# Expert weights loaded during the last chunk of scans, and the last chunk's routing interleaved with the first expert tiles

**Profiler page.** One profiled execution on the slowest core, in us unless ns is written; L12 is line 12 of the kernel. 1 busy time (PEld: TensorE's weight loads), 2 busy tenths in 40 slices (PEclk: granted clock), 3 DMA queues, 4 the chain that ended last, 5 costly groups with the idle time before them and its releaser, 6 DMA issues. The chain is left out here.

```text
span 1791.6 us, 25375 instructions
## 1 busy us (share of the span) xinstructions
PE 1260.3 (70%) x5848; PEld 900.1 (50%) x5911; DVE 1449.0 (81%) x2776; ACT 864.4 (48%) x1722; POOL 1160.1 (65%) x790
## 2 busy tenths in 40 slices
PE   6556576657648567567665665653899999999894
PEld 2334344434435434444443454542677777777552
DVE  3999999999999999999999998963555555555576
ACT  4756566465655555646646554411333333333222
POOL 0645656569749848847956976844576555555786
PEclk8777788789779689778878957755999999999997
DMA  8012002113103202302301310229665555555665
GB/s 274 35 36 83 1 32 70 30 44 123 53 24 110 87 4 98 117 1 73 117 30 32 123 52 19 71 87 410 206 197 182 162 167 167 165 162 161 251 230 192
DMA packets 103881, 200.53 MB, mean 112 GB/s; under 512 B 16497, under 2 KB 63729, under 8 KB 102769
## 3 DMA queue, kind: packets, MB, share of 16 engines
q1 hardware_dynamic: 82768, 133.42, 24.1%
q0 software_dynamic: 21024, 66.09, 9.9%
HBM read 124.74 MB, written 74.71 MB: 111 GB/s over the span
## 5 line engine op out<-in xcount | busy, mean ns | idle before, releaser
L895 POOL TENSOR_TENSOR dbu<-dtu,bb 128x1024 f32<-128x1024 f32 x256 | 603.4, 2358 | 303.4 <-DVE hc L983 298.9
L974 DVE TENSOR_TENSOR_SCAN h<-da_ps,carry,dbu 128x512 f32<-128x512 f32 x512 | 626.9, 1265 | 31.5 <-ACT da_ps L819 24.1
L819 ACT ACTIVATE da_ps<-dt,a_neg 128x512 f32<-128x512 f32 x512 | 348.9, 682 | 332.1 <-DVE h L974 330.2
L722 PE MATMUL y_ps<-identity,hc 128*128 128x128 f32 x2048 | 346.5, 326 | 122.7 <-DVE hc L983 121.9
L1425 POOL DMA_INDIRECT results<-g,place x224 | 214.5, 958 | 183.2 <-issue 102.6
L722 PEld LDWEIGHTS y_ps<-identity,hc 128*128 128x128 f32 x2048 | 311.0, 172 | 38.1 <-issue 23.6
L983 DVE TENSOR_TENSOR hc<-h,cb_ps 128x1024 f32<-128x1024 f32 x256 | 307.3, 1200 | 5.3 <-PE cb_ps L711 2.0
L711 PE MATMUL cb_ps<-bc,sel 128*128 128x512 bf16 x194 | 90.5, 466 | 295.9 <-DVE hc L983 295.8
L711 PEld LDWEIGHTS cb_ps<-bc,sel 128*128 128x128 bf16 x256 | 26.2, 102 | 516.7 <-DVE hc L983 503.3
L1318 PE MATMUL ps<-wgu,gT 128*128 x896 | 233.8, 384 | 0.8 <-DVE gT L1578 0.8
L410 POOL DMA_INDIRECT expert_rows<-x,rows_at x192 | 193.7, 1009 | 60.3 <-issue 40.8
(11 more groups left out here) (197 smaller groups left out, 1790.3 us busy)
## 6 DMA issues: line engine op xcount, KB each, us to landing
xg<-expert_rows SPq DMA_DIRECT2D x224, 160.0 KB
bb<-b_rows SPq DMA_DIRECT2D x128, 256.0 KB, 3.3
wgu<-results SPq DMA_DIRECT2D x32, 768.0 KB, 4.4
wgu<-guT_d SPq DMA_DIRECT2D x8, 1024.0 KB, 23.1
expert_rows<-pads POOLq DMA_DIRECT2D x2, 2560.0 KB, 10.6
xT<-xT_d SPq DMA_DIRECT2D x8, 512.0 KB, 3.9
xr<-x_d SPq DMA_DIRECT2D x8, 512.0 KB, 5.0
x_rows<-x SPq DMA_DIRECT2D x8, 512.0 KB, 4.2
```

The lines of the kernel that those rows point to most:

```text
L722: mm = pe.matmul(y_ps[:, t, m * P:(m + 1) * P], hc[:, s % 2, m, t * P:(t + 1) * P], ident[:], is_transpose=True, start=(s % NST == 0 and m ...
L819: act.activation(da_ps[:, m, :], dt[:, par, mt, :], ACT.Exp, scale=a_neg[:, mt, n:n + 1]).then_inc(da_full, 1)
L895: pool.tensor_tensor(dbu[:, s % 2], dtu[:, MH * half:MH * (half + 1), :], bb[:, n, :].unsqueeze(1).to_broadcast([P, MH, CH]), ALU.mult).th ...
L974: ve.tensor_tensor_scan(h[:, s % HR, m, :], da_ps[:, m, :], dbu[:, s % 2, m, :], carry[:, n, m0 + m:m0 + m + 1], ALU.mult, ALU.add).then_i ...
```

**Timings so far.**

| | us |
|---|---|
| median time (three runs, 1794.05 to 1795.5) | 1794.2 |
| time of the profiled execution | 1793.41 |
| its span in the profile | 1791.6 |
| TensorE busy | 1260.3 (70%) |
| VectorE busy | 1449.0 (81%) |
| ScalarE busy | 864.4 (48%) |
| GpSimd busy | 1160.1 (65%) |

**Computes.**

```python
# x: 4096 x 256
xz = x @ W_in.T;  x_in, z = split(xz)
u = silu(causal_conv4(x_in) + b_conv)
dt = softplus(u @ W_dt.T + b_dt);  B = u @ W_B.T;  C = u @ W_C.T
h_t = exp(dt_t * A) * h_(t-1) + dt_t * B_t * u_t;  y_t = sum_n C_t[n] * h_t[n]     # A = -exp(A_log)
x1 = layernorm(x + (y * silu(z)) @ W_out.T)
p = softmax(x1 @ router_weight.T)              # 32 experts
idx = top6(p + e_score_bias);  w = p[idx] / max(sum(p[idx]), 1e-12)
routed = sum over idx of w * (silu(x1 @ gate_e.T) * (x1 @ up_e.T)) @ down_e.T
shared = (silu(x1 @ sg.T) * (x1 @ su.T)) @ sd.T
out = layernorm(x1 + routed + shared)
```

**Patch.**

- The gate and up weights of the experts (and the weights of the shared expert) get a room of their own in SBUF that they share with those scan buffers that fall free first; SyncE loads them in the last chunk of scans, once the last chunk's projections and half products no longer read those buffers. The down weights are loaded behind the scans, half by SyncE and half by ScalarE, and are waited for at tile 3.
- Table A's row is made between the second and third transposes of the last output projection, and the tiles begin behind the output projection.
- The rest of the last chunk (layer norm, transposes, router product, choice, places, counts, table B) is put between tiles 4 and 31, which are written out step by step (four groups of eight on every engine that takes part).
- The routing keeps the two px banks; the transposes of a tile's rows (tx) share two banks with the down products (td); tx waits for the weighting five tiles back, and td for the copy of tx.
- GpSimd does 16 of the last 48 scatters ahead of the tiles and one at every third tile thereafter; before, 28 and then one at every third tile.

```diff
 PROLOGUE = [("IN", m) for m in range(KI)] + [("BC", 0)] + [("DT", m) for m in range(KI)]
-EPILOGUE = ([("GT", m) for m in range(KI)] + [("OUT", 0), ("OUT", 1), ("ROW", 0)] + [("RX", 0), ("RX", 1), ("LG", 1), ("RK", 0)]
-            + [("TOTAL", 1)])
+EPILOGUE = ([("GT", 0), ("GT", 1), ("ROW", 0), ("GT", 2), ("GT", 3), ("OUT", 0), ("OUT", 1)]
+            + [("RX", 0), ("RX", 1), ("LG", 1), ("RK", 0), ("TOTAL", 1), ("ROW", 2)])
...
+IN_ROOM = (("w_dt", KI * DI), ("w_bc", KI * 4 * BC), ("scr", KI * CH), ("vb", KI * CH), ("xin", KI * (TAPS - 1 + CH)),
+           ("u", KI * CH), ("w_in", KD * 2 * DI), ("xT", 2 * KD * CH), ("dt0", KI * CH), ("dt1", KI * CH))
+EARLY_ROOM = sum(n for _, n in IN_ROOM)
+assert EARLY_ROOM - KI * CH >= E * KD * 2 * EI
...
+        self.sgu = sb("sgu", [P, 2, KD, 2 * EI])
+        self.sd = sb("sd", [P, 2, D])
+
+
+        self.early_room = sb("early_room", [P, EARLY_ROOM])
+        self.wgu = self.early_room[:, 0:E * KD * 2 * EI].rearrange("p (e k n) -> p e k n", e=E, k=KD)
+        self.s_gu = sem("gate_up_weights_landed")
+        self.s_shared = sem("shared_weights_landed")
...
     def vector_task(self, ve, u, q, qpar, i, part=None):
...
+            if part in (None, 0):
+                ve.wait_ge(self.exp_done, q + 1)
+                ve.sem_inc(self.seen, 1)
+                then(ve.tensor_reduce(rs[:], prob, AX.X, ALU.add), alone=True)
+                then(ve.reciprocal(rs[:], rs[:]))
+                then(ve.tensor_tensor(prob, prob, rows(rs[:]), ALU.mult))
+                then(ve.tensor_tensor(slots, prob, cols(self.bias[:]), ALU.add), alone=True)
+            if part in (None, 1):
...
+            if part in (None, 2):
...
+            if part in (None, 3):
...
-        w_in = sb("w_in", [P, KD, 2 * DI])
-        w_dt = sb("w_dt", [P, KI, DI])
-        w_bc = sb("w_bc", [P, KI, 4 * BC])
+        room = {}
+        for name, n in IN_ROOM:
+            room[name] = after.early_room[:, sum(len_ for _, len_ in IN_ROOM[:len(room)]):][:, 0:n]
...
             load_rows(NCH - 2)
+            sp.wait_ge(px_full[bank(("DT", KI - 1))], use_no(("DT", KI - 1), NCH - 2, (True, True, True)) + 1)
+            sp.wait_ge(conv_step, KI * (TAPS - 1) * NCH)
+            sp.wait_ge(head_done, NCH)
+            sp.wait_ge(dt_done, KI * NCH)
+            sp.wait_ge(dtu_done, 2 * NCH)
+            sp.wait_ge(scan_done, SW * MH * (NCH - 1))
+            sp.wait_ge(zg_done, TS * NCH)
+            for e in range(0, E, 4):
+                sp.dma_start(after.wgu[:, e:e + 4], A["guT"][:, e:e + 4]).then_inc(after.s_gu, 16)
+            sp.dma_start(after.sgu[:], A["sguT"].rearrange("h (k p) n -> p h k n", p=P)).then_inc(after.s_shared, 16)
+            sp.dma_start(after.sd[:], A["sdT"].rearrange("h p n -> p h n")).then_inc(after.s_shared, 16)
             after.store_rows(sp, NCH - 2, 0)
             load_rows(NCH - 1)
...
-        tx_ps = px[:, :, 0:D]
-        tg_ps, th_ps, td_ps = (ps[:, 2 * i:2 * i + 2, 0:(P if i == 1 else D)] for i in range(3))
+        tg_ps, th_ps, tx_ps = (ps[:, 2 * i:2 * i + 2, 0:(P if i == 1 else D)] for i in range(3))
+        td_ps = ps[:, 4:6, D:2 * D]
...
-        ROW_AT = 15
-        row_ps = ps[0:1, 2 + ROW_AT % 2, P:3 * P]
+        PE_AT = {6: ("RX", 0), 7: ("RX", 1), 9: ("LG", 1), 17: ("RK", 0), 20: ("TOTAL", 1), 30: ("ROW", 2)}
+        ACT_AT = {4: ("NORM", 0), 7: ("RX", 0), 8: ("RX", 1), 11: ("PROB", 0)}
+        VE_AT = {10: ("LG", 1), 13: ("CHOOSE", 0), 14: ("CHOOSE", 1), 15: ("CHOOSE", 2), 16: ("CHOOSE", 3),
+                 18: ("PLACE", 0), 21: ("COUNTS", 0), 22: ("TABLE", 0), 23: ("TABLE", 1), 24: ("TABLE", 2),
+                 25: ("TABLE", 3), 26: ("TABLE", 4), 27: ("TABLE", 5), 31: ("ROW", 2)}
+        PEELED = 4
...
-            for e in range(0, E, 4):
-                sp.dma_start(wgu[:, e:e + 4], A["guT"][:, e:e + 4]).then_inc(s_w, 16)
-                sp.dma_start(wd[:, e:e + 4], A["dT"][:, e:e + 4]).then_inc(s_w, 16)
-            after.store_rows(sp, last_q, last_par)
-
+            sp.dma_start(wd[:, 0:E // 2], A["dT"][:, 0:E // 2]).then_inc(s_w, 16)
...
-            for u in EPILOGUE:
+            def use(u):
                 if u[0] == "ROW":
                     pe.wait_ge(after.px_free[0], last_use(u))
-                    rows_of_table(px[0:1, 0, 0:2 * P], 1).then_inc(after.px_full[0], 1)
-                    continue
-                after.tensor_use(pe, u, last_q, last_par, last_use(u), transposes_of(u, "epilogue", None))
-            for v in (0, 1):
-                pe.wait_ge(after.px_free[v], last_use(("TOTAL", 1) if v else ("RK", 0)) + 1)
-            pe.wait_ge(s_c, 16 * NC)
+                    rows_of_table(px[0:1, 0, 0:2 * P], 1 + u[1] // 2).then_inc(after.px_full[0], 1)
+                else:
+                    after.tensor_use(pe, u, last_q, last_par, last_use(u), transposes_of(u, "epilogue", None))
+
+            for u in EPILOGUE[:EPILOGUE.index(("RX", 0))]:
+                use(u)
...
-            pe.wait_ge(s_w, 16 * 2 * (E // 4))
+            pe.wait_ge(after.s_gu, 16 * (E // 4))
...
+                    wait(pe, y_done, i - 4)
...
+                    if valid(i, 0):
+                        pe.wait_ge(xgT_done, i + 1)
+                    if isinstance(i, int) and i == 3:
+                        pe.wait_ge(s_w, 16 * 2)
+                    pe.matmul(td_ps[:, 1 - q, :], hT[:, q, :], wd[:, bass.ds(e, 1), :], start=True, stop=True).then_inc(td_full, 1)
+                if isinstance(i, int) and i in PE_AT:
+                    use(PE_AT[i])
+
+            pipeline(pe, step, between=lambda: pe.wait_ge(tab_back, 2))
             pe.wait_ge(y_done, NTILE)
+            pe.wait_ge(after.s_shared, 16 * 2)
+            for v, u in ((0, ("ROW", 2)), (1, ("TOTAL", 1))):
+                pe.wait_ge(after.px_free[v], last_use(u) + 1)
             transposed(0)
...
+            act.dma_start(wd[:, E // 2:], A["dT"][:, E // 2:]).then_inc(s_w, 16)
             for m in range(KI):
                 after.scalar_task(act, ("GT", m), last_q, last_par, last_use(("GT", m)))
-            after.scalar_task(act, ("NORM", 0), last_q, last_par, None)
-            for m in range(KD):
-                after.scalar_task(act, ("RX", m), last_q, last_par, last_use(("RX", m)))
-            after.scalar_task(act, ("PROB", 0), last_q, last_par, None)
...
+                if isinstance(i, int) and i in ACT_AT:
+                    u = ACT_AT[i]
+                    after.scalar_task(act, u, last_q, last_par, last_use(u) if u[0] == "RX" else None)
+                    if u[0] == "RX" and u[1] == KD - 1:
+                        after.store_rows(act, last_q, last_par)
...
-            LEAD, EVERY = 4, 3
-            for m in range(LEAD):
-                after.pool_task(pool, ("SCATTER", m), last_q, last_par)
+                scatter(m)
             def step(i, r):
-                if isinstance(i, int) and i % EVERY == EVERY - 1 and LEAD + i // EVERY < TS * TOPK:
-                    after.pool_task(pool, ("SCATTER", LEAD + i // EVERY), last_q, last_par)
+                if isinstance(i, int) and i % EVERY == EVERY - 1 and LEAD + i // EVERY < 2 * TS * TOPK:
+                    scatter(LEAD + i // EVERY)
...
-            pipeline(pool, step, peeled=8)
+            pipeline(pool, step, peeled=12)
...
+            row(0, 0, NA)
+            for m in range(2):
+                after.vector_task(ve, ("OUT", m), last_q, last_par, last_use(("OUT", m)))
+            after.vector_task(ve, ("STATS", 0), last_q, last_par, [last_use(("OUT", v)) for v in (0, 1)])
...
+            def last_chunk(kind, m):
+                if kind == "LG":
+                    after.vector_task(ve, (kind, m), last_q, last_par, last_use(("LG", 1)))
+                elif kind == "CHOOSE":
+                    after.vector_task(ve, (kind, 0), last_q, last_par, None, m)
+                elif kind == "PLACE":
+                    after.vector_task(ve, (kind, 0), last_q, last_par, last_use(("RK", 0)))
+                elif kind == "COUNTS":
+                    ve.wait_ge(after.px_full[1], last_use(("TOTAL", 1)) + 1)
+                    ve.tensor_copy(C, px[:, 1, 0:E]).then_inc(after.px_free[1], 1)
+                    ve.wait_ge(after.px_free[1], last_use(("TOTAL", 1)) + 1)
+                elif kind == "TABLE":
+                    table_b(m)
+                else:
+                    row(m, NA, P)
...
-                if isinstance(i, int) and 4 <= i < 10:
-                    if i == 4:
-                        ve.wait_ge(after.px_free[1], last_use(("TOTAL", 1)) + 1)
-                    table_b(i - 4)
-
-            pipeline(ve, step, peeled=2, between=lambda: ve.wait_ge(tab_back, 2))
+                if isinstance(i, int) and i in VE_AT:
+                    last_chunk(*VE_AT[i])
+
+            pipeline(ve, step, between=lambda: ve.wait_ge(tab_back, 2))
```

(111 more changed lines are left out.)

13 lines of the change are left out of this document (6 added, 7 removed).

**Outcome.** The edit cost 0.77% of the run time.

The changed kernel takes 1809.29 us (median of 4 runs, 1806.81 to 1810.59) against 1794.85 us for the kernel before: the ratio is 1.0077, with a 95% interval of 1.0059 to 1.0094. It is slower by 0.8%. The profiled execution has a span of 1806.8 us, before 1791.6.

What follows compares the result with a forecast made beforehand. The prediction held that, where the change acts, nothing but order bounds the kernel. From 1794.2 us it took 27 us for the earlier tile start and added 11 us for routing inside the tiles: 1778 us, between 1767 and 1790.

Steps and rivals of the forecast that it cites:

- tiles that start 27 us earlier: Passage from scans to tiles: the output projection ends near 1222, so the tiles start 27 us earlier than 1248.75.
- 11 us that the moved routing costs among the first 32 tiles: Inside the tiles: moved TensorE work, about 4 us, and pipeline stalls, 6 to 7 us, together add 11 us.
- everything behind these tiles: After the tiles with routing: no added cost in the sum; table B already among the tiles, the tail unchanged.
- the strongest rival: All 224 tiles: shared-bank waits at 0.15 us a tile lose 34 us, giving 1812 us; slower given 0.08.
- The order of the step: Last output projection: table A's row ahead of its last two transposes, then the 9.2 us product, ending near 1222.
- the start of table A: Behind the last scan: table A starts a little before 1206 us.
- how long table A's row holds up the transposes behind it: Last output projection: table A takes about 6 us, the transposes behind it follow from about 1210.
- TensorE's own work: Inside the tiles: moved work paid in full, router product 1.8 us, with transposes, ranks and counts about 4 us.
- stalls: Inside the tiles: VectorE's 10 us of choice and places, and ScalarE's norm and table switches, stall the pipeline 6 to 7 us.
- The router product: Moved into the tiles: 3.6 us at half clock becomes 1.8 us at full clock.
- The early load of the weights: Last chunk of scans: VectorE is busy and DMA engines nearly idle, so the load should cost nothing there.

**Why the prediction was wrong.**

The forecast was 1778 us, 16 us faster; measured were 1809.3 us, 14.4 us slower. It was the sum of two terms: tiles that start 27 us earlier, and 11 us that the moved routing costs among the first 32 tiles. The step that failed first is what it left out: everything behind these tiles was taken as unchanged.

**The main cause of the slowdown is in work that moved or was added outside the routing: the eight loads of x1 (12.6 us), and two waits per tile (9.8 us).** Without these 22.4 us the same account leaves a gain of some 7 us: a start 17.3 us earlier and an end 2.3 us shorter, less 12.3 us in the first 32 tiles. The change moved the x1 loads (eight of 512 KB, wanted only after the tiles) from the steps of tiles 0 to 7 to the place between the two tables of tiles. Issued together there, they kept SyncE busy for 7.9 us, and the next row load, behind them on the same queue, took another 5.9 us. Three tiles there took 18.8 us instead of 6.2, which costs 12.6 us. With seven of the eight loads put back among the first tiles, the same three tiles took 6.9 us and the kernel 1798.6 us, 10.7 us less than the changed one. The prediction's sum had no term for them. The Trainium skill, page "DMA: Bandwidth & Descriptors", section "Queues, rings and completion order", says that on each DMA engine the descriptors of a queue are taken in ring order; the row load that lands 5.9 us after its issue, behind 4 MB on SyncE's queue, agrees with it.

**The two new waits cost 9.8 us, a third of what the prediction feared, and not through the banks.** The prediction gave as the strongest rival that transposes and down products share banks and wait for each other, at 0.15 us a tile, 34 us in all, which would give 1812 us. That 1809.3 us was measured is not this rival come true: measured was 0.05 us a tile, and all of it at the turn of every eight tiles, which take 14.75 us instead of 14.33. With the transposes in banks of their own from tile 32 on but both waits kept, eight tiles still took 14.71 to 14.82 us (15.01 for the last eight); with the waits gone as well, 14.23 to 14.47 us, and 8.8 of the 9.8 us behind tile 32 came back. So it is the waits and not the banks: the idle time before the first transposes of a group is 0.94 to 1.20 us without them and 1.44 to 1.58 us with them. That is the point where TensorE has just read eleven expert numbers into registers; inside the group the tiles keep their 1.63 us. Why the waits cost there is open. The first of them, for the weighting five tiles back, was over long before: that weighting ended 2.5 us ahead of the transposes. The second, ahead of the last down products of a group, is for a copy by ScalarE that ended 0.35 us later than the copy by VectorE for which they waited anyway. The reading of the registers stands behind these down products in TensorE's program, so it may simply begin 0.35 us later, or the waits may cost by their number; no run takes out one of them alone.

**The start of the tiles was set too early: 27 us expected, 17.3 us found at the first weighted result, 18.4 us at the first transposes.** The order of the step was right: table A's row stands ahead of the last transposes, then the output projection of 9.2 us (9.5 measured). Two terms were too small, by about 4 us each. The first is the start of table A. The prediction took it from the kernel before, a little before 1206 us. It started at 1210.47. Of these 4.4 us, 1.9 us are the scans, which ended later in this execution; the rest is the 56 KB load of the tile numbers, issued 0.4 us behind half of the down weights on another queue, which landed after 9.6 us among their 4 MB. With the down weights held back until this load and a smaller one had landed, the load took 3.0 us and the first result came 7.4 us earlier (6.7 us, counted from the end of the scans), in a kernel of 1802.8 us. The second term is how long table A's row holds up the transposes behind it. The prediction gave the table about 6 us, yet let the transposes follow at about 1210, 4 us after its start. They started at 1218.34, 7.9 us after it: 6.5 us for the table, the rest for turning it into a row and copying that out of the bank.

**The cost of the routing inside the tiles came out near the forecast, in part by luck.** Expected were 11 us, and tiles 0 to 32 took 12.3 us more than before. But the x1 loads were no longer among these tiles; with seven of them put back there, the same tiles took 15.8 us more than before. The two parts of the forecast were off in opposite ways: TensorE's own work was to grow by 4 us and its busy time grew by 7.9 us (56.65 to 64.54), with a granted clock of 0.96 in the mean; stalls were to add 6 to 7 us and TensorE's idle time grew by 4.5 us (7.30 to 11.75). The router product fell from 3.59 us to 1.87 us at the full clock, as argued.

**The early load of the weights was right, and it is what has the value.** It cost nothing visible in the scans: from one store of x rows to the next it took 109.6 us, with or without the load in between. Done alone, on the old order, it made the kernel 1781.3 us, a ratio of 0.9921 (0.9905 to 0.9938): the first result came at 1244.4 us instead of 1257.0, and the first 32 tiles took 63.95 us as before. Moving the routing into the tiles brings the first result to 1239.7 us, and to 1230.8 us with all three mended (the x1 loads back among the first tiles, the two waits gone from tile 32 on, the tile numbers loaded ahead of the down weights); but the first 32 tiles then take 76 and 82 us instead of 64. So the mended kernel starts its tiles 13.6 us earlier than the one with the early load alone and loses 18.4 us in the first 32: it takes 1784.5 us, 3.2 us more. The prediction gave one sum to both halves of the change and so did not see that all of the gain belongs to the first half, and that the second loses a little even when mended, where TensorE has 7% of idle time to give.

**What to carry to other kernels.**

Split a change that has several parts and cost each part on its own before adding: here the early load alone is worth 0.8%, and the rest of the change costs about 28 us on top of it, still 3 us once its side effects are mended. When work is taken out of a loop's steps, find where it landed, and look above all at bulk loads in front of a small load that the critical engine needs. Look at the turn of a loop as well as at its body: here two waits more per tile cost nothing inside the group of eight and about 0.4 us at its turn, where registers are read.

**What the runs showed of the hardware.**

- The 56 KB load that is broadcast to 128 partitions took 3.0 us from issue to landing with no weight load in flight; 4.3 us when the 4 MB of down weights followed only behind it, on its own queue (the kernel with the early load alone); and 9.6 us when a 2 MB load had been issued 0.4 us earlier on ScalarE's queue and another 2 MB followed at 0.5 us on its own.
- Two semaphore waits more per tile on TensorE, with values worked out from the loop's counter, cost together about 0.4 us for every eight tiles, all at the group's first transposes; inside the group the tiles kept their 1.63 us. Whether by their number or by a copy that ended 0.35 us later is not shown.
- After the gap between the tables, in which TensorE did nothing for 11.6 us, its granted clock had fallen: the stretch 1465 to 1470 us shows 0.50, the lower of the two levels, and the first four gate/up matmuls took 1.91 us against 1.03 us later. Over 1450 to 1500 us the mean is 0.86, where the stretch before shows 1.00.
- A load of 8.75 MB during the scans did not show in their time: from the store of x rows at 1042.10 us to the next at 1151.70 us it took 109.60 us in the kernel before, and 109.61 us in the one with the early load alone, with the load in between.
